# k split and placed instead of turned: an attention and FFN block on 8 cores

## The chip, the cores and the metric

One Trainium2 chip, all 8 cores, each with 2 of the 16 batches. The metric is the device time of the slowest core in microseconds (us). TensorE is called PE here, VectorE DVE, ScalarE ACT, GpSimd POOL and SyncE SP, as in the profile.

## The reference

```
x = x + attention(layernorm(x), ctx, ctx) @ W_proj.T + b_proj
x = x + ((silu(n @ wg.T) * (n @ wu.T)) @ wd.T)      with n = layernorm(x)
```

x and ctx are 16 x 256 x 256 (batches, tokens, features) in float32. The attention has 16 heads of 16 features, and each query sees the keys at most 64 tokens away. The queries are the normed x; keys and values are both ctx, taken as it comes. The feed-forward part has 768 hidden features and weights stored as integers.

## The kernel before

Each core holds two batches of 256 tokens, as four tiles of 128 tokens. The 16 heads of a batch are taken four at a time: groups 0 to 3 are batch 0, groups 4 to 7 are batch 1. A float32 operand of the scores is cut into a high part in f16 and a low part (the value minus its high part, in f16), and both lie on the rows of one matmul: a head takes four slots of 16 rows, so that high and low of q meet high and low of k in one pass.

For that, tokens must go from the rows to the columns. q and k of a group are turned on PE (`turn_parts`, line 569): 32 transposes of 128 x 32, 16 of them for k and 16 for q, into one bank, from which one copy (`stacking`, line 418 on DVE, 315 on ACT for groups 1 and 2) writes the 128 x 1024 tile `stack`. The high parts are cast on ACT (`k_high`, `q_high`); the low parts are subtractions: `k_low` and `q_low` of batch 0 on DVE (lines 413, 408), those of batch 1 on POOL (lines 241, 262).

The order of each engine is written out by hand, with semaphores between the engines. PE fills the start with 18 matmuls of float32 (`warm_up`, line 783), turns groups 0 and 1, and then goes through groups k = 0 to 7: `scores(k)` (line 593: scores with tokens of q on the rows, for the maxima alone), `sum_heads(k - 3)` (line 689: the probabilities times the values), `scoresT(k - 1, 0)` (line 666: the scores with keys on the rows, two heads), `turn_parts(k + 2)`, `neg_turn(k)` (line 646: the negated maxima), `scoresT(k - 1, 1)`. DVE takes the maxima of each group (lines 425 to 432) and copies the turned group and the turned maxima (`neg_copy`, line 434). ACT takes the exponentials of four heads of a group (`exps`, line 323). POOL cuts them to the band (`mask`, line 267: four instructions for four heads), and between two masks issues a transfer of the feed-forward weights (`weights`, line 244) and adds the bias to x (`add_bias`). The values lie beside ones (`vals`): POOL writes the ones after the last q_low of batch 0 (line 254) and copies the values (`values`, line 249) ahead of the first mask.

SP loads x and ctx by batch, and after the first `neg_copy` the projection's weights and the bias. After the groups come projection, second layernorm and the feed-forward part, which the change does not touch.

Of the kernel before, what the change touches and what calls it, by code (L numbers as in the profile page):

```python
# [7 lines left out]
F32 = mybir.dt.float32  # L8
F16 = mybir.dt.float16
# [18 lines left out]

SLOTS = 4
# [16 lines left out]
FILL_START, FILL_STEP = 18, 2  # L46
# [10 lines left out]
def build_program():  # L57
# [6 lines left out]
    ctx_in = dram("ctx", [P, NT, D], F32)  # L64
    wp_in = dram("wp", [P, DT, D], F32)
# [14 lines left out]
    with es:  # L80
# [18 lines left out]


        qparts = sb("qparts", [P, NT, HEADS, 2, DH], F16)
        kparts = sb("kparts", [P, NT, HEADS, 3, DH], F16)
        stack = sb("stack", [P, G, 2, 2, T], F16)
# [30 lines left out]
        ld_c = [sem(f"ctx_loaded{b}") for b in range(B)]  # L134
        ld_wp, ld_bias = sem("proj_loaded"), sem("bias_loaded")
# [6 lines left out]
        s_qh, s_ql0, s_ql1, s_kh, s_kl, s_kl0 = sem("q_high"), sem("q0_low"), sem("q1_low"), sem("k_high"), sem("k1_low"), sem("k0_low")  # L142
# [30 lines left out]
        def q_of(g, c, j):  # L173
            return stack[rows(c), g, 0, j]

        def k_of(g, c, j):
            return stack[rows(c), g, 1, j]

        def bank_turn(g):
            return psum[:, (TURN, STS[2], STS[1])[g] if g < 3 else TURN, :].bitcast(F16)  # L180
# [26 lines left out]
        with nc.Block() as block:  # L207

            @block.sync
            def _(sp):  # L210
                for b in range(B):
                    t = slice(b * QT, (b + 1) * QT)
                    sp.dma_start(X[:, t, :], x_in[:, t, :]).then_inc(ld_x[b], 16)
                    sp.dma_start(ctxs[:, t, :], ctx_in[:, t, :]).then_inc(ld_c[b], 16)


                sp.wait_ge(s_nc, 1)
                sp.dma_start(wpT[:], wp_in).then_inc(ld_wp, 16)
                sp.dma_start(bias[:], bias_in.partition_broadcast(P)).then_inc(ld_bias, 16)
# [6 lines left out]
            def _(pool):  # L226
# [11 lines left out]
                def k_low(b):  # L238
                    t = slice(b * QT, (b + 1) * QT)
                    pool.wait_ge(s_kh, b + 1)  # L240
                    nc.gpsimd.tensor_tensor(kparts[:, t, :, 1], ctxs[:, t].rearrange("p q (h d) -> p q h d", d=DH), kparts[:, t, :, 0],
                                            ALU.subtract).then_inc(s_kl, 1)
# [11 lines left out]
                pool.wait_ge(s_ql0, QT)  # L254
                nc.gpsimd.memset(vals[:, :, :, DH:VW], 1.0).then_inc(s_ones_v, 1)
# [3 lines left out]
                k_low(1)  # L259
# [4 lines left out]
                values(0)  # L264
                values(1)
# [18 lines left out]
                for g in range(G - 1):  # L284
                    mask(g, GROUP if g < G - 2 else 2)
                    if g < 6:
                        weights(g // 2, g % 2)
                    if g < 4:
                        if g == 0:
                            pool.wait_ge(s_xn1, NT)  # L290
                            pool.wait_ge(ld_bias, 16)
                        add_bias(g)
# [8 lines left out]
            def _(act):  # L301
# [3 lines left out]
                def k_high(b):  # L305
                    t = slice(b * QT, (b + 1) * QT)
                    act.wait_ge(ld_c[b], 16)
                    both = ctxs[:, t].rearrange("p q (h d) -> p (q h) d", d=DH).unsqueeze(2).to_broadcast([P, QT * HEADS, 2, DH])
                    nc.scalar.activation(kparts[:, t, :, 0:3:2].rearrange("p q h s d -> p (q h) s d"), both, ACT.Copy).then_inc(s_kh, 1)

                def root():
                    act.wait_ge(s_mv1, QT)
                    nc.scalar.activation(std1[:], mv1[:, 0:QT, 1], ACT.Sqrt, bias=eps[:]).then_inc(s_std1, 1)
# [567 lines left out]
```

## Time and profile before

| | |
|---|---|
| time, median of 3 runs (lowest to highest) | 75.27 us (74.85 to 75.32) |
| the profiled execution's own time | 75.35 us |
| its span on the slowest core (core 7) | 73.8 us |
| spans of the 8 cores | 72.1 to 73.8 us |
| busy on core 7: PE, DVE, ACT, POOL | 62.7, 45.6, 37.8, 33.4 us |

The span runs from the first to the last instruction of a core; the time is that of the whole execution, 1.55 us more here. All times in the rows count from the start of the span. A busy PE is a PE with work in its pipeline, so the share of an engine says less than the chain of waits, which follows the last instruction back to what released it.

### The profile page before, as it was taken

How to read it: one execution, taken by the hardware profiler on the slowest of the kernel's cores; microseconds unless marked ns; L12 is line 12 of the kernel's file. 1: busy time of each engine (PE TensorE's matmuls, PEld its weight loads, DVE VectorE, ACT ScalarE, POOL GpSimd, SP SyncE). 2: the span in 40 equal slices, each digit the busy share in tenths (PEclk: the TensorE clock that was granted, in tenths of full speed). 3: DMA queues.
4: the chain of work that ended last, by engine and by line, in shares of the span. 5: the costliest groups of instructions: out<-in, count | busy, mean ns of one | idle time of the engine just before them, and what ended most of it. 6: DMA issues, size and time to landing. Idle time of an engine off the chain costs nothing.

```text
span 73.8 us, 2668 instructions; the slowest of 8 cores (72.1 to 73.8 us)
## 1 busy us (share of the span) xinstructions
PE 62.7 (85%) x952; PEld 46.6 (63%) x952; DVE 45.6 (62%) x108; ACT 37.8 (51%) x87; POOL 33.4 (45%) x68
## 2 busy tenths in 40 slices
PE   0899979789769999998798899678998999999830
PEld 0899967466546666565464566365886878889500
DVE  0726979997926767676583505667483963468760
ACT  3405969564445655655505654477127284465600
POOL 4800055596989397979293850120007373300000
PEclk9999999999999999999999999999999999999998
DMA  0394000065043524544342500000000000002203
GB/s 0 66 369 134 0 0 9 0 111 116 0 47 68 77 39 24 91 31 84 22 85 27 88 0 0 0 0 0 9 0 0 0 0 0 4 9 71 71 24 118
DMA packets 2316, 3.31 MB, mean 45 GB/s; under 512 B 256, under 2 KB 1664, under 8 KB 2304
## 3 DMA queue, kind: packets, MB, share of 16 engines
q0 software_dynamic: 864, 1.18, 12.4%
q1 hardware_dynamic: 1440, 1.97, 9.1%
q8 instruction: 8, 0.13, 0.9%
q14 instruction: 4, 0.03, 0.2%
HBM read 3.80 MB, written 0.52 MB: 59 GB/s over the span
## 4 chain that ended last, share of the span: by engine, by line
PE 70%; issue 10%; DVE 9%; POOL 3%; ACT 3%; DVEq 0%; POOLq 0%; ACTq 0%
PE psum L765 14%; PE psum L785 10%; PE psum L704 7%; PE psum L778 6%; PE psum L739 5%; PE psum L680 4%; PE psum L588 4%; PE psum L628 3%; PE psum L684 2%; PE psum L609 2%; PE psum L622 2%; PE psum L655 2%; DVE neg L427 2%; PE psum L719 2%; PE psum L725 1%
## 5 line engine op out<-in xcount | busy, mean ns | idle before, releaser
L326 ACT ACTIVATE probs<-psum 128x384 f32<-128x384 f32 x32 | 13.9, 488 | 6.7 <-PE psum L684 6.5
L273 POOL TENSOR_SCALAR_AFFINE_SELECT probs<-probs 128x256 f32<-128x256 f32 (+2 forms) x32 | 14.2, 477 | 5.8 <-ACT probs L326 5.8
L785 PE MATMUL psum<-ident 128*128 128x128 f32 x40 | 7.9, 382 | 2.2 <-POOL ident L230 2.2
L431 DVE TENSOR_REDUCE neg<-psum 128x4 f32<-128x768 f32 x8 | 7.6, 955 | 3.0 <-PE psum L629 3.0
L785 PEld LDWEIGHTS psum<-ident 128*128 128x128 f32 x40 | 7.5, 292 | 2.2 <-issue 2.1
L296 POOL TENSOR_TENSOR hl<-hf,hh 128x256 f16<-128x256 f32 x6 | 4.0, 669 | 10.4 <-DVE var L459 7.4
L346 ACT ACTIVATE gs<-psum 128x256 f32<-128x256 f32 (+1 forms) x13 | 4.8, 367 | 7.2 <-PE psum L765 6.9
L477 DVE SCALAR_TENSOR_TENSOR hf<-psum,gs 128x256 f32<-128x256 f32 (+1 forms) x13 | 5.1, 402 | 4.2 <-ACT gs L346 4.1
L330 ACT ACTIVATE heads<-psum 128x256 f32<-128x256 f32 x8 | 3.1, 384 | 8.9 <-PE psum L704 8.9
L704 PE MATMUL psum<-probs,vals 128*32 128x192 f32 x128 | 6.7, 330 | 0.6 <-POOL probs L273 0.3
L778 PE MATMUL psum<-wdT,hh 128*128 128x256 f16 x24 | 5.9, 272 | 0.7 <-issue 0.3
L680 PE MATMUL psum<-negT,pick 64*128 64x192 f16 x64 | 5.9, 247 | 0.2 <-issue 0.2
L765 PE MATMUL psum<-xl,wgT 128*128 128x256 f16 (+1 forms) x26 | 6.1, 264 | 0.0
L765 PE MATMUL psum<-xh,wgT 128*128 128x256 f16 (+1 forms) x26 | 6.1, 264 | 0.0
L351 ACT ACTIVATE hh<-hf 128x256 f16<-128x256 f32 (+1 forms) x13 | 5.1, 394 | 1.9 <-DVE hf L477 1.9
L765 PE MATMUL psum<-xl,wuT 128*128 128x256 f16 (+1 forms) x26 | 6.1, 264 | 0.0
L765 PE MATMUL psum<-xh,wuT 128*128 128x256 f16 (+1 forms) x26 | 6.1, 264 | 0.0
L778 PE MATMUL psum<-wdT,hl 128*128 128x256 f16 x24 | 5.9, 272 | 0.0
L420 DVE COPY stack<-psum 128x1024 f16<-128x1024 f16 x6 | 4.1, 690 | 2.5 <-PE psum L588 2.4
L684 PE MATMUL psum<-stack 64*128 64x192 f16 x64 | 5.5, 242 | 0.0
L427 DVE TENSOR_REDUCE neg<-psum 128x4 f32<-128x512 f32 x8 | 5.4, 680 | 0.0
L704 PEld LDWEIGHTS psum<-probs,vals 128*32 128x32 f32 x128 | 3.9, 109 | 2.1 <-issue 1.8
(95 smaller groups left out, 148.8 us busy)
## 6 DMA issues: line engine op xcount, KB each, us to landing
X<-x SPq DMA_DIRECT2D x2, 256.0 KB, 4.3
ctxs<-ctx SPq DMA_DIRECT2D x2, 256.0 KB, 4.5
out<-yo SPq DMA_DIRECT2D x4, 128.0 KB, 1.9
wgT<-wg POOLq DMA_DIRECT2D x2, 192.0 KB, 3.6
wuT<-wu POOLq DMA_DIRECT2D x2, 192.0 KB, 3.5
wdT<-wd POOLq DMA_DIRECT2D x2, 192.0 KB, 3.5
wpT<-wp SPq DMA_DIRECT2D x1, 256.0 KB, 3.2
bias_all<-bias SPq DMA_DIRECT2D x1, 128.0 KB, 3.8
```

The lines of the kernel that those rows point to most:

```text
L273: nc.gpsimd.affine_select(out=p, in_=p, compare_op=ALU.is_ge, fill=0.0, base=base, pattern=[[0, size], [step, n]], channel_multiplier=cm). ...
L326: nc.scalar.activation(probs[:, n], bank_st(n)[:, 0:2 * BAND], ACT.Exp, scale=DH ** -0.5).then_inc(s_P, 1)
L351: nc.scalar.activation(hh[:, b, j, lo:hi], hf[:, n % GU_BUF, lo:hi], ACT.Copy).then_inc(s_hh, 1)
L427: nc.vector.tensor_reduce(max_into(g, 0), bank_outer.rearrange("p (c j k) -> p c j k", c=2, j=2), AX_X, ALU.max, negate=True).then_inc(s_m ...
L431: nc.vector.tensor_reduce(max_into(g, 1), psum[:, INNER:INNER + 2, 0:2 * BAND].rearrange("p c (j k) -> p c j k", j=2), AX_X, ALU.max, nega ...
L477: nc.vector.scalar_tensor_tensor(out=hf[:, n % GU_BUF, lo:hi], in0=bank_gu(n)[:, T + lo:T + hi], scalar=WSCALE * HSCALE, in1=gs[:, n % GU_ ...
L680: mm(bank_st(n + c)[:, q * BAND:(q + 1) * BAND], pick[rows(c), j], negT[rows(c), g % 2, q * WINDOW:q * WINDOW + BAND], start=q == 0 and no ...
L684: last = mm(bank_st(n + c)[:, q * BAND:(q + 1) * BAND], k_of(g, c, j)[:, q * P:(q + 1) * P], q_of(g, c, j)[:, q * WINDOW:q * WINDOW + BAND ...
L704: last = mm(psum[VW * r:VW * (r + 1), bank_sums(g), q * WINDOW:q * WINDOW + BAND], vals[:, b * QT + q, h0 + r, :], probs[:, GROUP * g + r, ...
L765: last = mm(bank_gu(n)[:, half * T + lo:half * T + hi], w[:, u, j * P:(j + 1) * P], part[:, b, u, lo:hi], start=u == 0 and v == 0, stop=u ...
L778: last = mm(bank_down(b * QT + q), part[:, b, j, q * P:(q + 1) * P], wdT[:, j, :], start=j == 0 and v == 0 and (b == 1 or q == 0), stop=j ...
L785: mm(psum[:, SUMS, 0:P], ident[:], ident[:], start=True, stop=True)
```

## The change

The host passes k in two more layouts besides ctx. `ctx_by_slot` is batch 0 with features on the rows, each head repeated over its four slots; `ctx_by_feature` is batch 1 with features on the rows, each repeated twice. So k needs no turning, and PE turns q alone: 16 transposes a group instead of 32, and `stack` halves to 128 x 512.

Batch 0 (groups 0 to 3): ACT multiplies the slots by 1 on the low rows and 0 on the high rows while it casts to f16 (`k_high`, 128 x 512), and POOL subtracts that from k (`k_slots`, 128 x 512): what stays is the high part on the high rows and the low part on the low ones. Four of each. Batch 1 (groups 4 to 7): `ctxF` is loaded after the first `neg_copy`; ACT casts it in two halves after the exponentials of groups 0 and 1, POOL subtracts in two halves after `mask(0)` and `mask(1)`, and SP places high and low parts by 16 transfers of 32 rows x 512 from `kparts` to `kslots`. `scores(4)` and `scores(5)` wait for the four transfers of their group, the last two of which need the low part of the first and of the second half.

Further: the root and reciprocal of batch 0 go tile by tile, the ones beside the values are written early, `q_high(3)` moves behind the first two exponentials, the values are copied after `mask(0)` and in the second round, `add_bias` starts two rounds later, the start has 14 matmuls instead of 18 and the fill after group 0 has 3 instead of 2, and `turn_parts(3)` stands before the first `neg_turn`.

```diff
-FILL_START, FILL_STEP = 18, 2
+FILL_START, FILL_STEP = 14, 3
...
+                def k_load(g):
+                    sp.dma_start(ctxT[:, g], ctxT_in[:, g]).then_inc(ld_k[g], 16)
...
+                x_load(0)
+                k_load(0)
+                k_load(1)
+                x_load(1)
+                k_load(2)
+                k_load(3)
                 sp.wait_ge(s_nc, 1)
+                sp.dma_start(ctxF[:], ctxF_in).then_inc(ld_f, 16)
+                ctx_load(0)
+                sp.dma_start(bias[:], bias_in.partition_broadcast(P)).then_inc(ld_bias, 16)
+                sp.wait_ge(s_nc, 2)
+                ctx_load(1)
...
+                def place(g, low):
+                    sp.wait_ge(s_fl if low else s_fh, g % 2 + 1)
+                    for c in range(2):
+                        r, f = c * ROWS + low * 2 * DH, (g - NG) // 2 * ROWS + c * 2 * DH
+                        sp.dma_start(kslots[r:r + 2 * DH, g], kparts[f:f + 2 * DH, low, g % 2]).then_inc(s_kg[g - NG], 16)
+                for g in range(NG, G):
+                    place(g, 0)
+                    place(g, 1)
+                sp.wait_ge(s_nc, 4)
                 sp.dma_start(wpT[:], wp_in).then_inc(ld_wp, 16)
...
+                def k_slots(g):
+                    pool.wait_ge(s_kh, g + 1)
+                    nc.gpsimd.tensor_tensor(kslots[:, g], ctxT[:, g], khigh[:, g], ALU.subtract).then_inc(s_k, 1)
...
                 for g in range(G - 1):
                     mask(g, GROUP if g < G - 2 else 2)
+                    if g < 2:
+                        if g == 0:
+                            values(0)
+                        pool.wait_ge(s_fh, g + 1)
+                        nc.gpsimd.tensor_tensor(kparts[:, 1, g], ctxF[:, g], kparts[:, 0, g], ALU.subtract).then_inc(s_fl, 1)
+                        if g == 1:
+                            values(1)
                     if g < 6:
                         weights(g // 2, g % 2)
...
+                def k_high(g):
+                    if g == 0:
+                        act.wait_ge(s_low, 3)
+                    act.wait_ge(ld_k[g], 16)
+                    nc.scalar.activation(khigh[:, g], ctxT[:, g], ACT.Copy, scale=is_low[:]).then_inc(s_kh, 1)
...
                 for g in range(G):
                     if g >= 2:
                         heads_copy(g - 2)
                     exps(g, range(0, 2))
+                    if g == 0:
+                        q_high(3)
                     exps(g, range(2, GROUP))
+                    if g < 2:
+                        act.wait_ge(ld_f, 16)
+                        nc.scalar.activation(kparts[:, 0, g], ctxF[:, g], ACT.Copy).then_inc(s_fh, 1)
...
+                    if g < NG:
+                        pe.wait_ge(s_k, g + 1)
+                    else:
+                        pe.wait_ge(s_kg[g - NG], 16 * SLOTS)
```

What POOL does from the start to the first mask, before:

```order
L236 MEMSET negT 128x512
L255 MEMSET vals 128x64x16 [waits q0_low]
L258 TENSOR_TENSOR rstd<-var,neghalf 128x2 [waits neghalf_ready,var1]
L241 TENSOR_TENSOR kparts<-ctxs,kparts 128x32x16 [waits k_high]
L262 TENSOR_TENSOR qparts<-xn,qparts 128x16x16 [waits q_high] x2
L252 COPY vals<-ctxs 128x32x16 [waits ctx_loaded0]
L252 COPY vals<-ctxs 128x32x16 [waits ctx_loaded1]
L273 AFFINE_SELECT probs<-probs 128x4x64 [waits probs]
```

And POOL from the same place to the second mask, now:

```order
L284 MEMSET vals 128x64x16 [waits pick_ready]
L288 TENSOR_TENSOR kslots<-ctxT,khigh 128x512 [waits k_high] x2
L304 TENSOR_TENSOR rstd<-var,neghalf 128x2 [waits neghalf_ready,var1]
L288 TENSOR_TENSOR kslots<-ctxT,khigh 128x512 [waits k_high]
L308 TENSOR_TENSOR qparts<-xn,qparts 128x16x16 [waits q_high] x2
L288 TENSOR_TENSOR kslots<-ctxT,khigh 128x512 [waits k_high]
L318 AFFINE_SELECT probs<-probs 128x4x64 [waits probs]
L318 AFFINE_SELECT probs<-probs 128x4x128 x2
L318 AFFINE_SELECT probs<-probs 128x4x64
L298 COPY vals<-ctxs 128x32x16 [waits ctx_loaded0]
L335 TENSOR_TENSOR kparts<-ctxF,kparts 128x512 [waits k1_high]
L293 DMA wgT<-wg 128x768
```

Until q_low of batch 0 was done POOL did nothing; now it subtracts twice in that time. Behind the q_low of batch 1 a fourth subtraction has come ahead of the first mask, and the values and half of batch 1's low part stand between the first mask and the second.

What ACT does from its second table load (the instruction named warm) on, before:

```order
L358 ACTIVATE warm<-eps 128x1 [waits table_warmed]
L317 ACTIVATE stack<-psum 128x1024 [waits turned]
L309 ACTIVATE kparts<-ctxs 128x32x2x16 [waits ctx_loaded1]
L317 ACTIVATE stack<-psum 128x1024 [waits turned]
L321 ACTIVATE qparts<-xn 128x16x16 [waits normed1] x2
L326 ACTIVATE probs<-psum 128x384 [waits scoresT] x8
```

And ACT from the same place, now:

```order
L412 ACTIVATE warm<-eps 128x1 [waits table_warmed]
L369 ACTIVATE stack<-psum 128x512 [waits turned]
L361 ACTIVATE khigh<-ctxT,is_low 128x512 [waits k_loaded2]
L369 ACTIVATE stack<-psum 128x512 [waits turned]
L361 ACTIVATE khigh<-ctxT,is_low 128x512 [waits k_loaded3]
L373 ACTIVATE qparts<-xn 128x16x16 [waits normed1]
L378 ACTIVATE probs<-psum 128x384 [waits scoresT] x2
L373 ACTIVATE qparts<-xn 128x16x16 [waits normed1]
L378 ACTIVATE probs<-psum 128x384 [waits scoresT] x2
L427 ACTIVATE kparts<-ctxF 128x512 [waits k1_loaded]
L378 ACTIVATE probs<-psum 128x384 [waits scoresT] x4
L427 ACTIVATE kparts<-ctxF 128x512 [waits k1_loaded]
```

The last high part of q, which POOL's last q_low needs, has moved behind two exponentials; the casts of batch 1's k stand behind the exponentials of groups 0 and 1 and wait there for a transfer.

## Rows read from the trace of the kernel before

**Rows 1.** Cores: span of the slowest core and its mean granted clock.

```profile
core 7: 73.8 us, clock 0.995
```

**Rows 2.** Page, part 4: the chain that ended last, by engine.

```profile
PE 70%; issue 10%; DVE 9%; POOL 3%; ACT 3%; DVEq 0%; POOLq 0%; ACTq 0%
```

**Rows 3.** Chain of waits, core 7, in order of time: start us, us, what.

```profile
2.15 7.15 PE psum L785 x36
9.30 0.59 PE psum L588 x32
...
20.88 0.57 issue
...
24.68 0.23 PE psum L609 x4
...
28.29 0.23 PE psum L609 x4
...
29.24 0.86 PE psum L704 x16
...
32.03 0.23 PE psum L609 x4
```

**Rows 4.** Timeline, core 7, start: start us, us, engine, line, tiles [idle before <-releaser].

```profile
5.28 0.75 DVE L393 BATCH_NORM_STATS2 st<-X 128x6 f32<-128x256 f32 x2 [1.39 <-DMA X<-x]
...
6.61 1.04 ACT L309 ACTIVATE kparts<-ctxs 128x1024 f16<-128x1024 f32 x1
...
7.08 0.74 DVE L401 TENSOR_SCALAR xn<-X,mv,rstd 128x256 f32<-128x256 f32 x2
7.59 0.74 ACT L321 ACTIVATE qparts<-xn 128x256 f16<-128x256 f32 x2
...
8.37 0.75 DVE L410 TENSOR_TENSOR qparts<-xn,qparts 128x256 f16<-128x256 f32 x2
...
9.98 0.69 DVE L420 COPY stack<-psum 128x1024 f16<-128x1024 f16 x1 [0.53 <-PE psum L588]
```

**Rows 5.** Timeline, core 7: DVE instructions that run beside POOL's.

```profile
2.26 1.27 DVE L496 CAST ident_b<-ident 128x128 bf16<-128x128 f32 x1
...
2.92 0.52 POOL L236 MEMSET negT<- 128x512 f16 x1
...
12.54 1.15 POOL L241 TENSOR_TENSOR kparts<-ctxs,kparts 128x512 f16<-128x512 f32 x1
13.10 0.74 DVE L401 TENSOR_SCALAR xn<-X,mv,rstd 128x256 f32<-128x256 f32 x1
```

**Rows 6.** Timeline, core 7: ACT and POOL from 14 to 20 us.

```profile
14.49 1.50 POOL L262 TENSOR_TENSOR qparts<-xn,qparts 128x256 f16<-128x256 f32 x2 [0.80 <-ACT qparts L321]
...
14.76 0.42 ACT L321 ACTIVATE qparts<-xn 128x256 f16<-128x256 f32 x1 [0.41 <-DVE xn L401]
...
15.54 0.87 ACT L326 ACTIVATE probs<-psum 128x384 f32<-128x384 f32 x2 [0.37 <-PE psum L684]
...
15.94 1.16 POOL L252 COPY vals<-ctxs 128x512 f32<-128x512 f32 x2
...
17.71 1.96 POOL L273 TENSOR_SCALAR_AFFINE_SELECT probs<-probs 128x256 f32<-128x256 f32 x4 [0.61 <-ACT probs L326]
19.61 0.73 POOL L247 DMA_DIRECT2D wgT<-wg  x1
```

**Rows 7.** Page, part 5: subtraction on POOL with rows unbroken: busy, mean ns | idle.

```profile
L296 POOL TENSOR_TENSOR hl<-hf,hh 128x256 f16<-128x256 f32 x6 | 4.0, 669 | 10.4 <-DVE var L459 7.4
```

**Rows 8.** Page, part 6: DMA issues, KB each, us from issue to landing.

```profile
out<-yo SPq DMA_DIRECT2D x4, 128.0 KB, 1.9
...
wpT<-wp SPq DMA_DIRECT2D x1, 256.0 KB, 3.2
```

**Rows 9.** Timeline, core 7: SP's issue after the first neg_copy.

```profile
14.43 0.33 SPq L218 DMA_DIRECT2D wpT<-wp  x1
```

**Rows 10.** Timeline, core 2: DVE's first instruction on x.

```profile
4.64 0.75 DVE L393 BATCH_NORM_STATS2 st<-X 128x6 f32<-128x256 f32 x2 [0.74 <-DMA X<-x]
```

More of the change, by code:

```diff
@@ L134, in build_program @@
         ld_c = [sem(f"ctx_loaded{b}") for b in range(B)]
+        ld_k = [sem(f"k_loaded{g}") for g in range(NG)]
+        ld_f = sem("k1_loaded")
+        s_fh, s_fl, s_kg = sem("k1_high"), sem("k1_low"), [sem(f"k_slots{g}_placed") for g in range(NG, G)]
         ld_wp, ld_bias = sem("proj_loaded"), sem("bias_loaded")
@@ L141, in build_program @@
         s_st1, s_mv1, s_std1, s_va1, s_rs1, s_xn1 = sem("stats1"), sem("mv1"), sem("std1"), sem("var1"), sem("rstd1"), sem("normed1")
[L142 removed]
+        s_rs0 = sem("rstd0")
+        s_qh, s_ql0, s_ql1, s_kh, s_k = sem("q_high"), sem("q0_low"), sem("q1_low"), sem("k_high"), sem("k_slots")
+        s_low = sem("is_low_ready")
         s_tn, s_stack, s_stackA = sem("turned"), sem("stacked"), sem("groups1_2_stacked")
@@ L258, in _ @@
                 nc.gpsimd.tensor_tensor(rstd1[:, QT:NT], var1[:], neghalf[:], ALU.pow).then_inc(s_rs1, 1)
-                k_low(1)
+                k_slots(2)
                 for i in range(QT, NT):
@@ L263, in _ @@
                                             ALU.subtract).then_inc(s_ql1, 1)
-                values(0)
-                values(1)
+                k_slots(3)
                 def mask(g, size):
@@ L359, in _ @@
                 stacking(1)
-                k_high(1)
+                k_high(2)
                 stacking(2)
+                k_high(3)
                 q_high(2)
-                q_high(3)
                 for g in range(G):
@@ L388, in _ @@
                 nc.vector.memset(neghalf[:], -0.5).then_inc(s_half, 1)
+                nc.vector.memset(is_low[:], 0.0).then_inc(s_low, 1)
+                dve.wait_ge(s_low, 1)
+                for c in range(2):
+                    nc.vector.memset(is_low[c * ROWS + 2 * DH:(c + 1) * ROWS], 1.0).then_inc(s_low, 1)
                 def stats(i):
@@ L456, in spread2 @@
                     t = slice(b * QT, (b + 1) * QT)
-                    variance(b, st2, mv2, s_st2, s_mv2)
+                    for i in range(b * QT, (b + 1) * QT):
+                        variance(i, st2, mv2, s_st2, s_mv2)
                     dve.wait_ge(s_mv2, (b + 1) * QT)
@@ L803, in _ @@
                     scoresT(k - 1, 0)
-                    if k + 2 < G:
+                    if 1 < k and k + 2 < G:
                         turn_parts(k + 2)
```

121 lines of the change are left out of this document (63 added, 58 removed).

## The prediction

> **What bounds the kernel now.** I read the cores first: core 7 is the slowest with a span of 73.8 us [rows 1], 1.55 less than its execution (75.35). The chain that ended last is 70% PE, and no other engine has more than 9% [rows 2]. The chain in order of time [rows 3] then shows where the change acts. The 18 warm-up matmuls hold PE from 2.15 to 9.30. In the loop PE is bound by itself: scores(4), (5) and (6) begin at 24.68, 28.29 and 32.03, so a group costs 3.6 to 3.7 us, and POOL and ACT ran beside it. The 32 turns of a group take 0.59. At 20.88 stands an "issue" piece of 0.57, in which PE waited for nothing that the profile shows.
>
> The start has two chains that meet. x lands and DVE begins at 5.28; the norms run from 7.08 to 7.82, ACT's high parts of q from 7.59, DVE's low parts to 9.12, and the copy of the first turned group runs from 9.98 to 10.67 [rows 4]. So low parts (9.12) and warm-ups (9.30) end together, and taking away either alone gives nothing.
>
> **The change, part by part.**
>
> *Turning.* 16 of 32 turns per group go: half of 0.59, so 0.28 a group. For groups 0 to 3 that falls into the start, where other things wait; for groups 4 to 7 it comes off PE's own time. The copy halves too: 0.69 for 1024 columns becomes about 0.4 for 512.
>
> *The start.* 14 warm-ups instead of 18 take 7.15 x 14/18 = 5.6 and end by 8, so low parts of q set the turn. Root, reciprocal and norm tile by tile cost DVE a few more small instructions; I let the norms end where they end now, near 7.85. ACT's cast of k is 128 x 512: between 0.37 (half of the 0.74 for two of 256 columns) and 1.04 (1024 columns), about 0.6. It runs from 6.95 to 7.55, then come the high parts of q to 8.35 and the next cast of k to 8.95.
>
> POOL's first k_slots can start at 7.63. A subtraction of 128 x 512 took 1.15 in broken rows [rows 5], and 0.67 is what half as many columns in unbroken rows take [rows 7]. These are the bounds; I take 1.1, near the row of the same size. So POOL subtracts until about 8.75, or 8.95 if the second norm, which began first, holds it up. The low parts of q on DVE want to begin at 8.0. The trace shows what such a meeting does: the norm that began at 13.10 took 0.74 instead of 0.37, and ended 0.15 after POOL's subtraction (12.54 to 13.69) [rows 5]. So an instruction of DVE that works from SBUF to SBUF may wait for POOL's to end. I take that for the low parts too: they run from 8.85 to 9.6 instead of to 9.12, half a microsecond late. The last eight turns follow, the copy runs from about 10.0 to 10.4, against 10.67: the start gains 0.25, no more.
>
> The Trainium skill (SBUF — State Buffer, "Who interferes with whom") says that a DVE instruction with two SBUF inputs contends with a POOL instruction that reads SBUF, and that whichever comes second is blocked until the first is through; the norm's row agrees, and for a subtraction no run here shows it. By this rule the sum below stands; without it, it is that of the second rival.
>
> *From the start to POOL's chain.* Group 0's first two exponentials now run from 15.54 to 16.41 [rows 6]; 0.25 earlier they end at 16.15. q_high(3), done by 15.18 now, comes behind them: 0.42 more, 16.6. From there POOL is never idle and sets the pace:
> - q_low(3), 0.75 (half of 1.50): 17.4
> - k_slots(3), 1.1: 18.5
> - mask(0), 1.9 (17.71 to 19.61): 20.4
> - values(0), 0.6 (half of 1.16): 21.0
> - low part of the first half of batch 1, 1.1: 22.1
> - weights(0), 0.75: 22.85
> - mask(1), 1.9: 24.75
> - low part of the second half, 1.1: 25.85 [rows 5, 6]
>
> *The placement.* SP then issues two transfers of 32 KB, the second 0.4 later (an issue takes 0.33 [rows 9]). No transfer from SBUF to SBUF stands in the trace. The bounds are none at all, and the 3.2 of 256 KB from HBM; the nearest row by size and queue is the store with 1.9 [rows 8], which I take. So group 4 is placed at 22.1 + 0.4 + 1.9 = 24.4 and scores(4) begins near 24.5 (now 24.68); group 5 is placed at 28.2 and scores(5) begins near 28.25 (now 28.29). PE alone could begin scores(4) at 24.68 - 0.25 - 0.28 - 0.57 = 23.6; so it stands idle there for 0.9, and the 0.57 at 20.88 costs nothing any more. Groups 6 and 7 are placed by 8 transfers that follow on SP in 3.4, before 32, and are not waited for. The projection's weights follow them, still ahead of the projection.
>
> *From scores(5) on.* 3.74 less one turn of 0.28: scores(6) at 31.7 instead of 32.03. mask(2) ends at 25.85 + 0.6 (values) + 0.6 (weights) + 1.9 = 28.95 and sum_heads(2) wants it at 28.25 + 0.95 = 29.2 (now 28.29 to 29.24 [rows 3]); just in time. After that no turn is left, and the rest moves by 0.33 as a whole.
>
> *ACT's wait.* ctxF is issued after the first neg_copy, 14.43 - 0.25 = 14.2 [rows 9]. It has 512 KB. Bounds: 3.2 for half of it and 6.4 for twice that [rows 8]; I take 4, as start and landing do not double. At 18.2 ACT casts 0.6 and begins group 1's exponentials at 18.8, half a microsecond later than without. The 0.9 that PE waits at scores(4) hides it. At 6.4 it would be 20.6, and scores(4) and (5) would come about 0.9 later than summed here.
>
> *At nothing:* the early ones beside the values (POOL waited for the low parts, 9.12, before it wrote them, and DVE does nothing before 5.28), the bias two rounds later (its first use is the residual behind the groups), the loads of k for groups 2 and 3 (ACT wants them only behind its table load and a copy, after 10).
>
> **Sum.** 75.35 - 0.33 = 75.0 for this execution; the median is 0.08 lower. It is worked out on a core whose x came late: DVE began at 5.28, on core 2 at 4.64 [rows 10]. Before, the warm-ups hid that; now the start follows x. Where the latest core lies between the two, 0.2 more is won. I forecast 74.8, with a range of its own of 74.2 to 75.4.
>
> **Rivals.**
> - *POOL takes both of its first subtractions ahead of the low parts (slower).* A cast of DVE took 1.27, from 2.26 to 3.53, past the end of the last of POOL's queued memsets (2.92 to 3.44) [rows 5]: it did not get in between them. The second k_slots may start as its cast ends (8.95 + 0.08), the moment the first one ends; it decides if POOL starts it before DVE is let in. Then the low parts come 1.1 later, and all of the chain: 76.1. Against it: the second subtraction was not queued long, it waits for ACT.
> - *The low parts are not held up.* They end at 8.75 instead of 9.6, and the whole chain comes 0.85 earlier: 74.1. For it: the row that waits has one input and is another instruction.
> - *The placement takes as long as a load.* At 3.2 instead of 1.9 scores(5) begins 1.3 later: 76.3. It is slower than now from a landing time of about 2.2 on. Against it: 32 KB instead of 256 and no HBM.
> - *POOL's subtractions of unbroken rows are short.* At 0.7, three in the chain and the first one at the start give 1.2 to 1.6 back; then PE bounds scores(4) at 23.6 and scores(5) still waits: 73.8.
>
> **How the numbers follow.** Forecast 0.52, both subtractions first 0.14, not held up 0.15, slow placement 0.09, short subtractions 0.05; the remaining 0.05 is for a PE clock that idling PE from 8 to 9.4 might cost, slower as well. Over 1% is about what a measurement of this kernel tells from no change: below 74.5 or above 76.0. Faster: 0.15 + 0.05 and a quarter of the forecast's share, 0.33. Slower: half of 0.14, 0.08 of the 0.09 and the rest's part, 0.18. Same: 0.49. The range is 73.9 to 76.3, from the second rival's end to the slow placement.
>
> **What would show it.** Right: low parts of q that begin as the first k_slots ends and not at 8; POOL without a gap from q_low(3) to the second low part; PE idle ahead of scores(4) and scores(5), ended by a transfer; a landing near 1.9; groups from 6 on as before. Wrong: low parts beside a running k_slots; PE without a wait at scores(4); exponentials of group 1 that begin after 20; a slowest core that is not the one whose x came last.

## The result and the profile after

The changed kernel took 80.74 us (median of 4 runs, 78.92 to 82.53) against 75.13 beside it; the ratio of the two kernels is 1.0554, interval 1.0465 to 1.0643. The forecast was 74.8 with a range of 73.9 to 76.3, so the kernel is slower by five per cent where I had forecast a time within 1% of the kernel before. The profiled execution took 79.88. In some executions, here and further down, one die (cores 0 to 3 or 4 to 7) was over 1% longer than the other; the ratios leave these out, and what is told without a ratio carries no verdict on time.

Cores first, as in [rows 1]: the span and the granted clock of two cores of the changed kernel.

```profile
core 1: 75.0 us, clock 1.000
...
core 3: 78.3 us, clock 0.930
```

Before, every core had 0.99 or more. Now seven cores lie between 0.927 and 0.978, and the one that kept its clock is the fastest. The page's chain by engine answers to [rows 2]:

```profile
PE 53%; DMA 14%; issue 9%; DVE 7%; POOL 6%; ACT 4%; SPq 2%; DVEq 0%; ACTq 0%; POOLq 0%
```

PE fell from 70% to 53%, and DMA, not in the chain before, has 14%: 10% for the load of x and 4% for the placement. The chain of waits of core 3 in order of time (start us, us, what) shows both, to be read against [rows 3]:

```profile
2.43 7.53 DMA X<-x
...
17.83 0.67 POOL qparts L308
...
19.57 1.48 POOL probs L318 x3
...
21.48 0.60 POOL vals L298
22.08 1.14 POOL kparts L335
23.28 0.51 SPq L258
23.84 3.25 DMA kslots<-kparts
27.09 0.35 issue
27.44 0.43 PE psum L669 x4
...
28.96 1.51 PE psum L764 x16
```

The first place is the placement. One reads down from POOL's last low part of q, through mask, values and the low part of batch 1, to SP's issue, a transfer of 3.25, and scores(4) at 27.44. Beside that transfer, from the moment at which the low part is done, POOL asks for the feed-forward weights. The same core's timeline:

```profile
23.16 0.73 POOL L293 DMA_DIRECT2D wgT<-wg  x1
...
27.44 0.43 PE L669 MATMUL psum<-masks,ident_b 64*64 64x256 bf16 x4 [2.44 <-DMA kslots<-kparts]
...
33.02 0.41 PE L669 MATMUL psum<-masks,ident_b 64*64 64x256 bf16 x4
```

Scores(4) waits 2.44 for the placement, scores(5) at 33.02 for nothing. The last row of the chain is sum_heads: 1.51 for what takes 0.86 in [rows 3]. Why, the same core's stretches show (busy us and instructions of PE, its weight loads, DVE, ACT and POOL, then granted clock, DMA share, GB/s):

```profile
10.00:12.00 2.00, 1.05 (x34) 0.81 (x38) 1.76 (x7) 1.97 (x4) 1.31 (x2) 1.00 0.06 23
12.00:14.00 2.00, 2.00 (x40) 1.72 (x32) 2.00 (x3) 1.84 (x4) 1.66 (x2) 0.70 0.00 0
14.00:16.00 2.00, 1.98 (x30) 1.32 (x30) 1.70 (x4) 0.42 (x1) 0.71 (x2) 0.50 0.14 25
...
26.00:28.00 2.00, 0.56 (x14) 0.56 (x16) 0.00 (x0) 0.00 (x0) 2.00 (x3) 0.61 0.33 76
28.00:30.00 2.00, 1.97 (x33) 1.24 (x26) 1.28 (x2) 0.00 (x0) 1.99 (x6) 0.50 0.66 62
```

Twice PE idled (it is busy for 1.05 and 0.56 of 2), and twice the clock then fell to 0.50, the lower of its two levels (1.2 GHz).

The second place is the start. Timeline of core 3, in the columns of [rows 4]:

```profile
6.35 1.16 POOL L288 TENSOR_TENSOR kslots<-ctxT,khigh 128x512 f16<-128x512 f32 x1 [1.39 <-ACT khigh L361]
6.61 1.51 DVE L477 TENSOR_TENSOR qparts<-xn,qparts 128x256 f16<-128x256 f32 x2 [0.32 <-ACT qparts L373]
...
10.05 0.43 DVE L456 BATCH_NORM_STATS2 st<-X 128x6 f32<-128x256 f32 x1 [1.94 <-DMA X<-x]
...
10.40 0.41 DVE L482 COPY stack<-psum 128x512 f16<-128x512 f16 x1
...
10.95 0.30 PE L669 MATMUL psum<-masks,ident_b 64*64 64x256 bf16 x4 [2.14 <-DVE stack L482]
```

The pair of low parts takes 1.51 instead of 0.75, as forecast, and still ends by 8.12. But then DVE stands at stats(2) until x of batch 1 lands, and the copy of the first turned group is queued behind it. PE waits 2.14 for that copy. The DMA issues (KB each, us to landing) answer to [rows 8]:

```profile
X<-x SPq DMA_DIRECT2D x2, 256.0 KB, 5.0
...
kslots<-kparts SPq DMA_DIRECT2D x16, 32.0 KB, 2.9
```

To see the sum on all cores I took the start of scores(k) from each core's timeline; the numbers are means over eight cores, in us:

```
                 scores(0)  0 to 3  3 to 4  4 to 5  5 to 6  6 to 7  mean span
before             10.27     9.35    3.93    3.72    3.79    4.86     72.8
after              10.39    10.03    6.21    5.05    3.54    4.85     77.0
```

The loss of 4.2 is 0.1 at scores(0), 0.7 up to scores(3), 2.3 ahead of scores(4) and 1.3 ahead of scores(5); 0.25 comes back by the turns that are gone. All eight cores wait for the placement at scores(4), for 2.0 to 2.9. At scores(5) only two do, for 0.56 and 0.94; on the other six PE, whose clock had fallen on every one of them, comes to it late by itself.

### The profile page after: what moved, and what is told of

Its sections match the earlier page's. It is cut to its first block, busy times and chain, and to the rows that moved or that the text cites. A ratio compares the mean times of both kernels' runs of the same rounds, so it can differ in the third digit from the quotient of the medians.

```text
span 78.3 us, 2457 instructions; the slowest of 8 cores (75.0 to 78.3 us)
## 1 busy us (share of the span) xinstructions
PE 62.9 (80%) x818; PEld 45.6 (58%) x818; DVE 45.2 (58%) x111; ACT 38.8 (49%) x92; POOL 39.0 (50%) x73
## 4 chain that ended last, share of the span: by engine, by line
PE 53%; DMA 14%; issue 9%; DVE 7%; POOL 6%; ACT 4%; SPq 2%; DVEq 0%; ACTq 0%; POOLq 0%
PE psum L825 13%; DMA X<-x 10%; PE psum L764 6%; PE psum L838 5%; PE psum L799 5%; DMA kslots<-kparts 4%; PE psum L740 3%; PE psum L688 3%; PE psum L669 2%; POOL probs L318 2%; PE psum L682 2%; PE psum L744 2%; PE psum L644 2%; PE psum L845 2%; PE psum L779 2%
## 5 line engine op out<-in xcount | busy, mean ns | idle before, releaser
L845 PE MATMUL psum<-ident 128*128 128x128 f32 x34 | 6.6, 374 | 2.2 <-POOL ident L275 2.2
L764 PE MATMUL psum<-probs,vals 128*32 128x192 f32 x128 | 7.3, 354 | 0.6 <-POOL probs L318 0.3
L845 PEld LDWEIGHTS psum<-ident 128*128 128x128 f32 x34 | 6.1, 279 | 2.2 <-issue 2.1
L740 PE MATMUL psum<-negT,pick 64*128 64x192 f16 x64 | 6.6, 266 | 0.7 <-ACT probs L378 0.6
L288 POOL TENSOR_TENSOR kslots<-ctxT,khigh 128x512 f16<-128x512 f32 x4 | 4.6, 1154 | 4.5 <-ACT khigh L361 4.5
L669 PE MATMUL psum<-masks,ident_b 64*64 64x256 bf16 x32 | 2.8, 336 | 4.6 <-DMA kslots<-kparts 2.4
L744 PE MATMUL psum<-stack,kslots 64*128 64x192 f16 x64 | 6.1, 263 | 0.0
L463 DVE TENSOR_SCALAR xn<-X,mv,rstd 128x256 f32<-128x256 f32 x8 | 4.3, 554 | 2.5 <-POOL rstd L327 2.2
```

The costliest lines, as they stand in the source:

```text
L740: mm(bank_st(n + c)[:, q * BAND:(q + 1) * BAND], pick[rows(c), j], negT[rows(c), g % 2, q * WINDOW:q * WINDOW + BAND], start=q == 0 and no ...
L744: last = mm(bank_st(n + c)[:, q * BAND:(q + 1) * BAND], k_of(g, c, j)[:, q * P:(q + 1) * P], q_of(g, c, j)[:, q * WINDOW:q * WINDOW + BAND ...
L764: last = mm(psum[VW * r:VW * (r + 1), bank_sums(g), q * WINDOW:q * WINDOW + BAND], vals[:, b * QT + q, h0 + r, :], probs[:, GROUP * g + r, ...
L845: mm(psum[:, SUMS, 0:P], ident[:], ident[:], start=True, stop=True)
```

## The experiments

Theories: the start is late because q stands behind k; the placement costs its wait; the fallen clock adds to both. The rivals are in the expectations. A fill is a row of matmuls that nothing reads, put where PE would idle. Ratios are against the kernel before in the same comparison.

**Clock and start, one edit each.** e1: fills for PE ahead of scores(0), (4) and (5).

```diff
+                fill(6, SUMS)
...
+                    if k == NG:
+                        fill(12, OUTER)
+                    if k == NG + 1:
+                        fill(4, OUTER)
```

> Only matmuls that nothing reads are added on PE where it stands idle in the changed kernel: 6 ahead of scores(0), 12 ahead of scores(4), 4 ahead of scores(5). Theory 1 (PE's clock falls to half after the two idle stretches and that is more than half of the loss): the granted clock stays at 1.00 up to the last slices on all cores and the time falls from about 80.7 to 77 to 78.5. Rival (PE waits for others anyway, so a slow clock costs nothing): the clock stays up but the time stays within 1 us of 80.7, or rises by the 2 to 3 us of the fills.

Measured 81.7, ratio 1.0805 (1.0709 to 1.0901). The clocks came up to 0.977 to 1.0, but core 0 with a clock of 1.000 has a span of 76.9: the fills ended in part after the data whose wait they filled, so the run doesn't price the clock.

e2: x of batch 1 third in SP's queue instead of fourth.

> SP loads the second half of x third instead of fourth, ahead of batch 0's second k. Theory 2 (DVE stands in stats(2) for a late x, with the copy of the first turned group queued behind it, and PE idles): scores(0) begins 0.5 to 1 us earlier on the cores on which it began after 10.5, the first stretch of half clock is shorter or gone, and the time falls by 0.7 to 2. Rival (all loads are slowed alike by the amount of data of 8 cores, order does not matter): x lands less than 0.3 earlier and the time stays within 0.5.

79.88, ratio 1.0553 (1.0452 to 1.0655): no change. x landed after 4.8 to 6.9 instead of 5.7 to 7.5, but the first turned copy came no earlier: the low parts of q ended late as well.

e4: POOL waits for the low parts of q before its first k_slots.

```diff
+                pool.wait_ge(s_ql0, QT)
                 k_slots(0)
```

> POOL's first two subtractions wait until DVE has both low parts of batch 0's q. Theory (the low parts took 1.51 instead of 0.75 because they wait for POOL's subtraction): the pair takes 0.75 again and ends 0.75 earlier. Time: since the copy of the first turned group stands behind the late x on most cores, nothing or up to 0.5 us is won. Rival (1.51 has another cause): the pair keeps 1.5.

80.78 (78.82 to 82.1), without a ratio; scores(0) begins at 10.19 on average instead of 10.39. The timeline of its core 3 shows the mechanism by itself:

```profile
6.70 0.82 DVE L478 TENSOR_TENSOR qparts<-xn,qparts 128x256 f16<-128x256 f32 x2 [0.22 <-ACT qparts L374]
7.73 1.15 POOL L288 TENSOR_TENSOR kslots<-ctxT,khigh 128x512 f16<-128x512 f32 x1 [2.77 <-DVE qparts L478]
```

0.82 for the pair when POOL is kept away, 1.51 when it subtracts beside it. The Trainium skill (SBUF — State Buffer, "Who interferes with whom") says that between DVE and POOL the order of issue decides which of two instructions that contend is blocked. This pair of runs now shows it for a subtraction: in the changed kernel POOL began at 6.35 and ended at 7.51, DVE's pair began at 6.61 and ended 0.61 behind POOL.

e8: k of batch 0 laid by group in HBM, so that a load is one piece.

> The host lays k of batch 0 by group, so that each 256 KB load is one piece in HBM instead of 128 rows of 2 KB at a step of 8 KB; nothing else changes. Theory A (the step slows the early loads): landings of x and k of 3.8 to 5.2 us as x had before, stats(2) 1 us earlier or more. Rival (the amount of data asked for at once is what makes them late): landings within 0.4 us of those of the changed kernel (x1 5.7 to 7.5), time within 1%.

81.02 in its one run; x of batch 1 landed after 5.7 to 6.6, k after 5.3 to 6.6 in the middle of each core's four (5.5 to 7.5 in the changed kernel). Nothing like 3.8 to 5.2: the step of 8 KB isn't the main cause.

**The placement.** e3: weights start two rounds later, two a round.

```diff
-                    if g < 6:
-                        weights(g // 2, g % 2)
+                    if 2 <= g < 5:
+                        weights(g - 2, 0)
+                        weights(g - 2, 1)
```

> The feed-forward weights are issued by POOL in pairs after masks 2, 3 and 4, none after masks 0 and 1. Theory 3 (the transfers that place the last parts of groups 4 and 5 run beside the weights' packets, which start at the same moment, and land after 3.3 us for that): they land after 1.9 to 2.3, scores(4) begins 1.5 to 2 us earlier (0.7 of that is the issue that leaves POOL's chain ahead of the second half), and the time falls by 1.5 to 2.5. Rival (transfers of 32 rows from SBUF to SBUF take 3 us by themselves): landing stays at 3 or above, scores(4) begins at the same time and scores(5) 0.7 earlier.

79.77, without a ratio: by its time it isn't told from the changed kernel. Its profile tells more. The fourth transfer of group 4, the last that scores(4) waits for, lands after 1.8 to 2.1 on the eight cores, where it took 3.2 to 3.8; from the end of the low part to scores(4) go 3.1 on average instead of 4.3; and 3 to 4 falls from 6.21 to 4.80, 4 to 5 from 5.05 to 3.86 (table below). Core 3:

```profile
20.49 1.16 POOL L335 TENSOR_TENSOR kparts<-ctxF,kparts 128x512 f16<-128x512 f32 x1
```

```profile
24.70 0.30 PE L670 MATMUL psum<-masks,ident_b 64*64 64x256 bf16 x4 [0.82 <-DMA kslots<-kparts]
```

So the weights that POOL asked for at that moment made nearly all of the landing's excess. What is left of the wait is 0.8 to 1.2 on six cores, near the 0.9 that the prediction had put there. The time doesn't follow: five cores now wait at group 6, whose transfers are under way when the weights are asked for (5 to 6 grows from 3.54 to 4.31), and in this profile scores(3) came 0.65 later to begin with.

e6: the low part of batch 1 left out, the 16 transfers kept.

> Leaves the low part of batch 1's k out: the 16 transfers stay, all from the high part, and POOL's two subtractions for them go, so every placement can start when ACT has cast (18 to 19 us). Theory A (what costs is POOL's chain to the low part and the landing behind it): the fourth transfer of group 4 lands before 22.5, PE begins scores(4) without a wait for it, no half clock near 27 us, slowest span 73.5 to 75.0, time 75 to 76.5. Rival (16 transfers cost by themselves, wherever they stand, or the late start is what decides): scores(4) still after 24.5 on most cores, time 78 or more.

79.48 (76.83 to 80.54), without a ratio. My theory's numbers were not met: 3 to 4 is 4.96 on average (5.46 on cores 0 to 3, 4.45 on cores 4 to 7), better than 6.21 and not the 3.93 of before. Core 1, timeline:

```profile
18.26 0.63 ACT L425 ACTIVATE kparts<-ctxF 128x512 f16<-128x512 f32 x1 [1.00 <-DMA ctxF<-ctx_by_feature]
...
18.96 3.91 SPq L258 DMA_DIRECT2D kslots<-kparts  x4
...
25.52 0.30 PE L667 MATMUL psum<-masks,ident_b 64*64 64x256 bf16 x4 [1.79 <-DMA kslots<-kparts]
```

Four issues take 3.91 (one took 0.33 in [rows 9]), and with the landing scores(4) is at 25.5 though POOL is out of the way. Where the four went out in 2.4, on core 7, PE waits for none. So without POOL's low part 1.25 of the loss at scores(4) goes (6.21 to 4.96) and about 1.0 stays. That isn't the transfers' own time: in this run too POOL asks for weights while they are under way, at 20.75 on core 1, and the fourth lands after 3.0 to 4.5 on the eight cores, against the 1.8 to 2.1 of e3.

e5: 18 matmuls at the start, 9 ahead of scores(4).

> 18 matmuls at the start again, and 9 more ahead of scores(4), where every core of the changed kernel stood idle by 3 us or more; none ahead of scores(5). The result is the same. Theory A (the PE clock that falls after an idle PE costs the slowest core what it has beyond core 1, which kept its clock: a span of 75.0 against 78.3): clocks at 0.99 or more on most cores, scores(4) where it was (24.5 to 27.5), the slowest span 75.5 to 76.5, the time 77 to 78. Theory B (the late transfers alone set the end, the clock only fills the time that is waited anyway): clocks up, but spans as now, 77.5 to 78.3, time 79.5 to 80.5.

79.89, ratio 1.0614 (1.0505 to 1.0723); in the table below 4 to 5 falls from 5.05 to 3.79, while 3 to 4 grows by 0.3. The slowest core is one whose clock had fallen at the start (core 7, 0.95, 78.0).

e7: batch 1 as batch 0, by slot: no transfer from tile to tile. The weights also start a round later.

```diff
-                sp.dma_start(ctxF[:], ctxF_in).then_inc(ld_f, 16)
+                k_load(4)
                 ctx_load(0)
+                k_load(5)
...
+                    if g < NG:
+                        k_slots(NG + g)
...
-                    else:
-                        pe.wait_ge(s_kg[g - NG], 16 * SLOTS)
```

> Batch 1 like batch 0: four more loads of 256 KB by slot behind the first two neg_copies, a cast on ACT behind the exponentials of groups 0 to 3, and a subtraction on POOL after each of their masks; no transfer from tile to tile. The result is the same; weights stand one round later and values(1) after the fifth mask. Theory A (the placement by transfers is the loss; the subtractions fit): k of group 4 is ready near 22, scores(4) starts by 24.0 without an idle PE, no half clock in the loop, span 73.0 to 74.5, time 74.5 to 76. Rival (POOL becomes the bound with 1.1 more in each of four rounds, 1.9 + 1.1 + 0.75 = 3.75 against 3.65 of PE): sum_heads and scoresT wait for masks, span 75.5 to 77.

78.11, ratio 1.0349 (1.028 to 1.0418), below the changed kernel's interval: the placement, with the weights beside it, is a cause. 3 to 4 is 3.88 again. But core 1 shows something new inside scores(4):

```profile
25.74 0.21 PE L664 MATMUL psum<-kslots,stack 64*64 64x128 f16 x1 [2.12 <-issue]
```

"Issue": PE waited for nothing that the profile names. The DMA view has a queue of kind "instruction", whose packets of 16 KB number seven; the DMA records give their times.

f2: one load of e7 moved later.

> The kernel with batch 1 by slot (78.1), with one load of k (group 7) moved behind the third neg_copy, and the values of batch 1 ahead of it. The result is the same. There PE stood still for 1.0 to 2.1 us inside scores(4) on three cores, and went on 1.4 us after a 16 KB packet of its instruction queue had arrived late, among the loads asked for at 20. Theory A (the loads hold up PE's instructions): with less asked for at 20, the packet comes before 22.5, no standstill over 0.5 us in scores(4), those cores 1 to 2 us shorter, time 76.5 to 77.8. Rival (the packet is asked for late whatever the loads do): the standstill stays on two cores or more, time 77.8 to 78.5.

77.96, without a ratio; standstills of 1.6 and 2.2 us on two cores instead of three: nothing told apart yet.

**Start, again, and both.** f1: x ahead of k, q ahead of k, and 16 matmuls at the start instead of 14.

```diff
                 k_load(0)
-                k_load(1)
                 x_load(1)
+                k_load(1)
+                sp.wait_ge(s_ql0, QT)
                 k_load(2)
...
-                k_high(0)
                 q_high(0)
                 q_high(1)
+                k_high(0)
```

> The changed kernel with its start in another order: x of batch 1 as the third load and k of groups 2 and 3 only after the low parts of q, ACT's high parts of q ahead of its first cast of k, 16 matmuls at the start. The result is the same; batch 1's k still goes through the 16 transfers. Theory A (the start is late because q waits behind k in the loads, on ACT and at POOL): low parts of q in 0.76 and done by 8.2, scores(0) at 9.0 to 9.8 on all cores (9.8 to 10.95 before), no half clock from 12 to 15.5; the wait ahead of scores(4) and the half clock behind it stay; time 78 to 79.5. Rival (the start is hidden behind the late placement, which follows ACT's cast of a transfer and not the start): scores(0) earlier but scores(4) where it was, 25.5 to 27.5, time within 0.7 of 80.7.

79.08, ratio 1.0505 (1.0435 to 1.0575). All scores(0) begin by 9.74 and 0 to 3 is 9.64 instead of 10.03; the low parts take 0.43 each. In the mean span that is 1.1; by the time alone it isn't told from the changed kernel.

f3: f1's start with f2's slots.

> Both: batch 1 by slot with group 7's load later, and the start in the other order. The result is the same. Theory A (three causes add up: placement, late start, fallen clock): scores(0) by 9.8, clocks 0.99 or more on seven cores, no wait for k at scores(4), spans 71 to 73, time 73 to 74.8, faster than the kernel before. Rival (POOL, without a gap from 16 us on with 3.85 a round against 3.65 of PE, takes over): masks late for sum_heads from group 3 on, time 75 to 76.5.

0.9892 (0.9804 to 0.998). Slots without the start gave 1.0349, the start without slots 1.0505; both together give 0.9892. Standstills of 1.2 to 1.8 us remain on four cores.

g3: f1 with 9 matmuls ahead of scores(4).

> The changed kernel with the start in the other order (79.1), and 9 matmuls ahead of scores(4) where PE waits 2.4 to 3 us for the placement. The result is the same. Theory A (behind that wait PE ran at half clock for 5 to 7 us, which cost 1.3 to 1.9): clocks 0.99 or more on seven cores, scores(5) 3.5 to 4.2 behind scores(4) (4.2 to 5.4 without), spans 74.2 to 75.3, time 76.7 to 77.6; what is left against the kernel before, 1.5 to 2, is the wait itself. Theory B (the half clock falls into time that is waited for scores(5) anyway): clocks up, scores(5) where it was at 29.2 to 31.5, time within 0.5 of 79.1.

78.57, ratio 1.0406 (1.0337 to 1.0476), between the two theories: 4 to 5 is 4.26 (5.03 without), 3 to 4 is 6.72 (6.38), net 0.4 in these two steps, while the mean span stays at 76.0 and the intervals of the two runs overlap. I had priced the half clock at 1.3 to 1.9; part of it lies in time that scores(5) waits anyway: with the fill it waits 0.7 to 1.7 for the placement on five cores, without on one.

f4: the kernel before with 12 matmuls at the start instead of 18.

> The kernel before with 12 matmuls at the start instead of 18, nothing else. The result is the same. Theory A (an idle PE ahead of scores(0) drops the clock, and that costs): PE idle from 7 to 9, the granted clock at 0.5 somewhere from 10 to 16 us on four cores or more, time 76.5 to 78.5. Theory B (low parts of q end at the same time, so the matmuls at the start do nothing for the end): clock as before, time within 0.5 of the kernel before.

Theory A fell: ratio 0.9911 (0.9862 to 0.9959), a little faster. The clock fell on one core of eight, whose x came last (DVE began at 5.99). Core 6 and then core 1, idle ahead of the first turn, and core 6 behind it:

```profile
9.31 0.41 PE L588 MATMUL psum<-ident_h,kparts 128*32 128x128 f16 x16 [2.25 <-DVE kparts L415]
```

```profile
7.93 0.41 PE L588 MATMUL psum<-ident_h,kparts 128*32 128x128 f16 x16 [1.33 <-DVE kparts L415]
```

```profile
10.00:12.00 2.00, 1.90 (x57) 1.58 (x58) 1.54 (x6) 1.20 (x3) 0.90 (x1) 0.50 0.03 8
```

After 2.25 idle core 6 ran from 10 to 12 at a clock of 0.50 (the last fence, its stretches) and scores(1) came 3.4 behind scores(0) instead of 2.9; after 1.33 core 1 kept 1.00. So an idle PE can cost its clock, but in this profile six matmuls fewer did so on one core of eight. On average scores(0) begins at 9.90 instead of 10.27.

**What stops PE.** g1: f3 with all loads in one row from 8 us on.

> The kernel with batch 1 by slot and the start in the other order, with all loads of ctx and of batch 1's k asked for in one row behind k of groups 2 and 3, from 8 us on, where the transfer engines stood idle from 9 to 13; none waits for a neg_copy. The result is the same. Theory A (loads asked for at 16 to 20 hold up PE's instruction packets and the values): the packet that came at 21.6 to 22.5 on the cores that stood still comes by 20.5, no standstill over 0.5 us in scores(4), values(0) without a wait, scores(5) by 26.5 on all cores, spans 71 to 72.5, time 73 to 74.2. Rival (the packet comes when PE's own stream asks for it): standstills of 1.2 to 1.8 as before, spans 72 to 74.5, time 74.4 to 76.

1.0242 (1.0169 to 1.0316) of the kernel before, where f3 had 0.9892, and both expectations missed in the same telling way: all eight cores now stand still, earlier, in the turn at 18.4 to 20.5. Core 0, the DMA view's queues (packets, MB, share) from 8 to 18.2 us, then from 18.2 to 19.3:

```profile
q1 hardware_dynamic: 1244, 2.18, 80.6%
q14 instruction: 1, 0.01, 0.2%
```

```profile
q1 hardware_dynamic: 35, 0.03, 11.2%
q8 instruction: 1, 0.02, 5.3%
```

and its PE:

```profile
20.51 0.61 PE L626 MATMUL psum<-ident_h,qparts 128*32 128x128 f16 x15 [3.09 <-issue]
```

While the loads held the engines, no packet of queue 8 came (in f3 the first came at 12); as they drained, it came, and PE went on. The same in six places, from the DMA records and the timelines (us); in all of PE's "issue" standstills over 0.6 from e7 on, the last column lies between 1.2 and 1.6:

```
run, core          16 KB packet from, took    PE goes on    after its end
before, core 7         17.39   2.58             21.44           1.47
e7, core 0             23.80   1.04             26.25           1.41
e7, core 1             23.35   0.95             25.74           1.44
e7, core 5             22.20   0.99             24.44           1.25
g1, core 0             18.27   0.94             20.51           1.30
h2, core 2             28.38   1.06             30.86           1.42
```

The first line is the "issue" piece at 20.88 in [rows 3]: it was a late packet of PE's instructions. That queue 8 is PE's is read from these times and from the count: eight packets before with 952 matmuls, seven in the changed kernel with 818. The Trainium skill (Runtime: NRT & Kernel Launch, "Instruction fetch mechanics") says that an engine's instructions come in blocks of 16 KiB by a DMA queue of its own and that crossing a block is mostly hidden. The packets' size agrees; under loads the crossing isn't hidden here: 3.09 us.

g2: g1 with POOL's fourth k_slots ahead of its last low part of q.

> The same, and POOL's fourth k_slots moved ahead of its last low part of q, into the 2 us in which POOL waits for that. The result is the same. Theory A (POOL, with 3.85 a round against 3.65, is what holds a round up now): first mask 1.1 earlier than in the run beside it, time 0.3 to 0.8 shorter. Rival (PE sets the pace, POOL's masks are in time): time within 0.3 of the run beside it.

1.0204 (1.0135 to 1.0273), within 0.4% of g1: PE stood still in it as before, so it says nothing of POOL.

h1: f3 with the last two loads behind the fourth neg_copy, the projection's weights behind the fifth.

```diff
                 k_load(6)
-                ctx_load(1)
-                sp.wait_ge(s_nc, 3)
-                k_load(7)
...
                 sp.wait_ge(s_nc, 4)
+                k_load(7)
+                ctx_load(1)
+                sp.wait_ge(s_nc, 5)
```

> The kernel with batch 1 by slot and the start in the other order (that run: 0.989 of the kernel before), with the last two loads, k of group 7 and the second half of ctx, behind the fourth neg_copy (22.5 us) instead of the second and third; the projection's weights go behind the fifth. The result is the same. Theory A (PE's instruction packet stands behind loads): between 19 and 22 us nothing is asked for, the packet comes by 21 on seven cores, no standstill over 0.5 us in scores(4), spans 71.3 to 72.8, ratio 0.965 to 0.98. Rival (the packet's time is PE's own): packets at 21.5 to 22.5, standstills of 1.2 to 1.8 on three cores or more, ratio 0.985 or more.

0.9825 (0.9785 to 0.9866). The second packet comes at 19.6 to 20.6 on all cores, no standstill in scores(4) is left; three cores stand 0.7 to 1.2 at the third, near 29.5.

h2: h1 with g2's edit.

> The same, and POOL's fourth k_slots ahead of its last low part of q. The result is the same. Theory A (POOL, busy without a gap from 16 us on, holds some rounds up): masks 1 us earlier, ratio 0.004 to 0.01 lower than in the run beside it. Rival (PE sets the pace): ratio within 0.004 of it.

1.0211 (1.0157 to 1.0265): both missed, with the sign against me. POOL asks for the first weights 0.6 earlier (23.2 instead of 23.8 on average), and the third packet comes later than in h1 (25.6 to 26.6): from 27.4 to 28.4 on the cores that stand 0.9 to 2.1 us, 26.4 on two that don't. That the one makes the other is argued, not shown.

h3: h1 with weights and the projection's load a round later.

> The kernel of the run with spaced loads (0.9825 of the kernel before), with the first feed-forward weights one round later and the projection's weights behind the sixth neg_copy instead of the fifth. The result is the same. There PE still stood for 0.7 to 1.2 us inside its turn at 29.5 on three cores, and its third packet took 1.7 to 2.6 us on them instead of 0.9 to 1.5. Theory A (it shares the transfer engines with these two): the third packet takes 1.5 or less and is in by 27.5, no standstill over 0.5 us at 29.5, spans 71.2 to 72.2, ratio 0.97 to 0.982. Rival (the packet's time has nothing to do with them, and the slowest core is set by PE): standstills on two cores or more, ratio 0.982 or more.

0.9807 (0.9759 to 0.9855), 73.94 us: the lowest median of the study, not told from h1. The interval of f4, the cheap edit to the kernel before, begins at 0.9862, just above this one. One standstill over 0.5 is left, of 0.65 on core 4; the third packet still takes 1.9 and 2.1 on two cores. Its slowest core, another one, and its chain by engine:

```profile
core 4: 72.4 us, clock 1.000
core 5: 71.8 us, clock 1.000
```

```profile
PE 68%; issue 12%; DVE 10%; ACT 3%; POOL 2%; DVEq 0%; POOLq 0%; ACTq 0%
```

The starts of scores in the runs that carry the verdicts, as above:

```
                 scores(0)  0 to 3  3 to 4  4 to 5  5 to 6  6 to 7  mean span
after              10.39    10.03    6.21    5.05    3.54    4.85     77.0
e3 weights later   10.61    10.46    4.80    3.86    4.31    5.06    76.0
e5 fill at 4       10.37    10.08    6.51    3.79    3.49    4.86     76.0
e6 no low part     10.40    10.06    4.96    4.21    3.64    4.85     75.0
f1 start            9.54     9.64    6.38    5.03    3.61    4.86     76.0
g3 start, fill      9.79     9.82    6.72    4.26    3.66    4.85     76.0
e7 by slot         10.14    10.20    3.88    4.80    3.63    4.86     74.4
f3 both             9.40     9.51    4.03    4.51    3.76    4.88     73.0
g1 loads early      9.63    10.65    4.42    3.46    3.59    4.85     73.5
h3                  9.39     9.49    3.73    3.50    3.87    4.85     71.9
```

## Why the prediction was wrong

- **The placement was sized wrong; this is the main step.** I took 0.4 for an issue and 1.9 for the landing, by the store of [rows 8], and put nothing for the feed-forward weights, though the prediction's own list has POOL ask for them at 22.1, when the placement starts. On core 3 it is 4.2 from the low part's end (23.22) to scores(4) (27.44): 0.5 of issue, 3.25 of transfer, 0.4 after it. The mean over eight cores is 4.3 for the 2.4 forecast. The store had the engines to itself, and where the placements have them, the 1.9 holds (e3: 1.8 to 2.1, and 3.1 in all). POOL's chain up to there was forecast well: the low part ends at 22.3 on average, for 22.1. The rival "as long as a load" had the size and the turning point of 2.2; I gave it 0.09 because the transfers are small, and size was not what decided. Its 76.3 was too low as well: it has neither start nor clock.
- **A queue position was left out of the start.** I let POOL's lock and the turn set the first copy, at about 10.0, and gained 0.25. The sum hung the start on the first half of x; on core 3, the slowest, that came early (DVE began at 3.80), and the second half decided. The copy waits at 10.40 behind stats(2), and that for an x which now stands behind two loads of k (7.5 to landing, for 4.5 on core 7 before). Scores(0) came 0.1 later on average instead of 0.25 earlier. The lock itself was forecast rightly: 1.51 on seven cores, 2.47 on one, the case of the first rival; e4, without it, begins scores(0) 0.2 earlier. Of the edits tried, only q ahead of k in loads, on ACT and so at POOL gives the start back (f1: scores(0) 0.85 earlier). That fewer warm-ups alone give nothing was read on the core whose x came latest; on average f4 begins scores(0) 0.37 earlier.
- **The clock got a chance of 0.05** and fell on seven cores. With the late start, 0.7 was lost up to scores(3); behind the placement, fills gave back 1.0 net in e5 and 0.4 in g3. Idle time alone doesn't decide it: core 1 of the changed kernel waited 2.31 ahead of scores(4) and kept 1.000, core 3 fell after 2.14 at the start. What does is open.
- **Right:** subtractions of unbroken rows are not short (1.16); POOL runs without a gap from q_low(3) to the second low part; groups 6 and 7 are not waited for; each turn less is worth 0.25 (0.28 forecast); ctxF lands in 3.2 to 5.0 (4 taken).
- **"The 0.57 at 20.88 costs nothing any more"** was right for this change, where PE waits there anyway, and the most costly piece to leave unexplained: as soon as the placement was gone it came back as 1 to 3 us.

What stays open: how much each of the other transfers adds to a landing (1.8 to 4.7 among the 16 of core 3), what brings the clock down, and when PE's packets are asked for, which the trace doesn't show.

## What to carry to other kernels

Size a transfer by what else is in flight when it is issued, and count the issues of the queue ahead of it; a row from a stretch with nothing else in flight is a lower bound. A load moved in a queue moves every engine whose in-order queue has an instruction on it, here a copy behind stats. When a unit of loads is added, look at where "issue" gaps of PE stand and keep the transfer engines free ahead of them: in this kernel the same loads asked for in one row cost 2.4% against the kernel before (g1), and spread out they let it win 1.75% (h1).

## What the hardware showed that was not expected

PE's instructions share the transfer engines with data: seven or eight 16 KB packets a run; where one came late PE went on 1.2 to 1.6 us behind its end, and while 1244 data packets moved none of them came for 10 us (g1, core 0). Transfers of 32 KB from tile to tile landed after 1.8 to 2.1 with the weights away and after 3.2 to 3.8 beside them (e3 and the changed kernel, the fourth of each core). And k of batch 1 loaded four times over (1 MB) beats loading 512 KB and placing it on the chip: 1.0349 against 1.0554, with the weights a round later besides, though the larger loads are what then holds up the instructions.
